# Causal mask added on VectorE while it takes the row minimum, with the transposes three steps behind the scores

## Chip, core and metric

The kernel runs on one core of a Trainium2 chip. The metric is device time in microseconds (us) of one launch; lower is better. The core has a matrix engine (TensorE, "PE" in the profile; its weight loads are "PEld"), VectorE ("DVE"), ScalarE ("ACT"), GpSimd ("POOL") and SyncE ("SP"), which here only issues DMAs. Matrix products land in PSUM, everything else lives in SBUF.

## What is computed

One block with a layer norm, causal attention with 16 heads of 64, a mixture of 64 experts with three experts per token, and a gated residual. x is 2 x 1024 x 128 in fp32.

```python
xn = layernorm(x)
q, k, v = (einsum('ahe,bce->bach', W, xn) for W in (W_Q, W_K, W_V))
scores = einsum('bach,baCh->bacC', k, q)            # rows come from k, columns from q
masked = where(tril(ones(n, n)), scores, -1e10)
attn = softmax(masked / sqrt(64))
s = einsum('aeh,bach->bce', W_O, einsum('bacC,baCh->bach', attn, v))
f = top3_experts(xn, gate_w, gate_b, w1, b1, w2, b2)
out = x + s * silu(f)
```

## The kernel before

**Items.** Heads are taken in 8 pairs. A pair has 32 items (`ITEMS`), numbered t: batch b (2), row tile i of 128 rows (0 to 7), head h of the pair (2). Item t of a batch with row tile i has n = 128(i + 1) columns, for only the lower triangle is computed. So items 0 and 1 are 128 columns wide, items 14 and 15 are 1024 wide, and item 16 starts again at 128 with the second batch. k is scaled by -1/8, so that the score tile holds minus the scaled score and softmax needs the row's minimum.

**One item** passes four engines. `scores(t)` on PE writes n columns into PSUM bank `ps_s[t % 2]` (L618 and L619, the high and low halves of a split into fp16 parts) and then adds the mask on the diagonal tile by one more product, `ident_b` by `mask` (L621). `minima(t)` on DVE takes the row minimum of that bank (L1047). `exponentials(t)` on ACT reads the same bank and writes exp(min - score) to `probs[t % 4]` with the row sum (L787). `transposes(t)` on PE turns each 128x128 tile of `probs` (L633), up to four of them into one of two banks `ps_t`. The last group of an item is copied to `probsT` by ACT (L806), and where i is 4 or more the first group of four is copied by DVE (L1062).

**Order.** Every engine runs a fixed program, step by step. At step s PE issues `scores(s)`, then `transposes(s - 2)`, then the uses of the table for that kind of pair; DVE issues `minima(s)`, the copy of item s - 2 and its part of the uses; ACT the exponential of s, the copy of s - 2 and its part. Steps 0 and 1 of a pair still transpose items 30 and 31 of the pair before. `scores(s)` waits until exponential s - 2 is done, because it has to free the bank. A transpose group waits until its `ps_t` bank, filled two groups earlier, was copied.

**Uses** are all the other products, in two banks `ps_m` that take turns: projections q, k and v of the next pair, `rsum` (row sums made wide, L661), `pv` (probabilities by v, L682), `out` (times W_O, L690), and the parts of the experts, `tok`, `up`, `hidT`, `down` (L697 to L714). `pv` of (batch 1, upper rows) belongs to the pair before and needs its item 31; its result is multiplied on DVE into `z_sb` (L1091), and `out` reads that. Tables exist for pair 0 (FIRST), pair 1 (SECOND), pairs 2 to 6 (MIDDLE, a loop), pair 7 (FINAL) and an end. The five Gelus of a pair run on ACT at step 2 (L872).

**Both ends.** Before the pairs there is a prologue with the layer norm. In pair 0 DVE also does the routing (`ROUTING`). At step 11 of pair 7 the last expert's result is made; 48 gathers on POOL (L551), the weighted sum of them on DVE and the output follow.

Of the kernel before, what the change touches and what calls it, by code (L numbers as in the profile page):

```python
# [55 lines left out]
E, CAP, HID, K = 64, 64, 512, 3  # L56
HB = HID // P
EPS = 1e-5
MASKED = 1e10 / 8
SCALE = -1.0 / 8  # L60
GRP = 4
W4 = GRP * P
QUARTERS = TILES // GRP
ITEMS = 2 * B * ROWS
MID_FFN, LAST_FFN = 5, 2
LAST = PAIRS - 1
SLOTS = 4
SPLIT_STEP = 19
PROLOGUE_USES = 6
PAST_END = 1 << 20  # L70
# [3 lines left out]
def row_tile(t):  # L74

    return t // (2 * ROWS), (t % (2 * ROWS)) // 2, t % 2


def chunk_plan():
# [9 lines left out]


MIDDLE = {
    1: [("rsum", 1, 1)], 2: [("pv", 1, 1)], 4: [("out", 1, 1), ("hidT", 0)], 5: [("q", 1, 0), ("q", 1, 1)],
    7: [("down", 0), ("hidT", 1)], 8: [("tok", 0)], 9: [("tok", 1), ("down", 1), ("hidT", 2)],
    10: [("hidT", 3)], 11: [("k", 1, 0), ("k", 1, 1)], 12: [("down", 2), ("down", 3)],
    13: [("hidT", 4), ("v", 1, 0)], 14: [("rsum", 0, 0), ("up", 0)], 15: [("pv", 0, 0)],
# [12 lines left out]
}  # L108

SECOND = {  # L110
    1: [("rsum", 1, 1)], 2: [("pv", 1, 1)], 4: [("out", 1, 1)], 5: [("q", 1, 0), ("q", 1, 1)],
    11: [("k", 1, 0), ("k", 1, 1)], 13: [("v", 1, 0)], 14: [("rsum", 0, 0)], 15: [("pv", 0, 0)],
    16: [("out", 0, 0), ("v", 1, 1)], 17: [("rsum", 0, 1)], 18: [("tok", 0)], 19: [("tok", 1), ("up", 0)],
# [55 lines left out]
def build(nc, x, wq, wk, wv, wo, gate_w, gate_b, w1, b1, w2, b2, out):  # L169
# [6 lines left out]
    with ExitStack() as ctx:  # L176
        def sb(name, shape, dt=F32):
            return ctx.enter_context(nc.sbuf_tensor(name, shape, dt))
# [4 lines left out]
        def sem(name):  # L183
            return ctx.enter_context(nc.semaphore(name))
# [5 lines left out]


        ident = sb("ident", [P, P])
        ident_b = sb("ident_b", [P, P], BF16)
        mask = sb("mask", [P, P], BF16)
        earlier = sb("earlier", [P, P], BF16)
        ones_b = sb("ones_b", [P, P], BF16)
        iota_e = sb("iota_e", [P, E])

        xn = sb("xn", [P, TILES, D])
        xT_hl = sb("xT_hl", [P, 2, B * S], F16)  # L200
# [38 lines left out]
        gate_sum = sb("gate_sum", [P, TILES, 1])  # L239
        to_slot = sb("to_slot", [P, TILES * K], U32)  # L240
        from_slot = sb("from_slot", [P, TILES * K], U32)

        hid_flat = hid[:, :, :].rearrange("p a b -> p (a b)")
        hot = w1_sb[:, :, :, :].rearrange("p a b c -> p (a b c)").rearrange("p (t k e) -> p t k e", t=TILES, k=K)
# [50 lines left out]
        stacked = [sem(f"stacked{b}") for b in range(B)]  # L295
        hi_ready = sem("hi_ready")
        scores_ready = sem("scores_ready")
        min_ready = sem("min_ready")
        exp_ready = sem("exp_ready")
        rec_made = sem("rec_made")  # L300
# [211 lines left out]
        @block.gpsimd  # L512
        def _(pool):
            def link(n, ins):
                ins.then_inc(pool_chain, 1)
                pool.wait_ge(pool_chain, n)

            pool.memset(ident[:, :], 0.0)
            pool.memset(ident_b[:, :], 0.0)
            pool.memset(mask[:, :], MASKED)  # L520
            pool.memset(earlier[:, :], 1.0)
            pool.memset(ones_b[:, :], 1.0)
            link(1, pool.memset(iota_e[:, :], 0.0))
            diagonal = dict(compare_op=ALU.not_equal, fill=1.0, base=0, pattern=[[-1, P]], channel_multiplier=1)
            above = dict(compare_op=ALU.is_gt, fill=0.0, base=0, pattern=[[1, P]], channel_multiplier=-1)
            pool.affine_select(out=ident[:, :], in_=ident[:, :], **diagonal)
            pool.affine_select(out=ident_b[:, :], in_=ident_b[:, :], **diagonal)
# [29 lines left out]
        def _(pe):  # L557
# [45 lines left out]
            def body(p, kind):  # L603
                steps = PLAN[kind][0]

                def scores(t):
                    b, i, h = row_tile(t)
                    if t % (ITEMS // 2) == 0:
                        pe.wait_ge(stacked[b], 192 * (p + 1))
                    if kind != "first" or t >= 2:  # L610
                        pe.wait_ge(exp_ready, p * ITEMS + t - 1)
                    rows = slice(P * i, P * i + P)
                    n = P * (i + 1)
                    for c in range(0, n, W4):
                        cols = slice(c, min(c + W4, n))
                        o = ps_s[t % 2][:, cols]
                        has_diagonal = cols.stop == n
                        pe.matmul(o, k_hh[b][:, h, rows], q_hl[b][:, h, cols], start=True, stop=False)  # L618
                        last = pe.matmul(o, k_ll[b][:, h, rows], q_hl[b][:, h, cols], start=False,  # L619
                                         stop=not has_diagonal)  # L620
                    last = pe.matmul(ps_s[t % 2][:, P * i:n], ident_b[:, :], mask[:, :], start=False, stop=True)  # L621
                    last.then_inc(scores_ready, 1)

                def transposes(p, t):
# [93 lines left out]
                for s in range(ITEMS):  # L718
                    if kind != "end":
                        scores(s)  # L720
                    if s < 2 and kind != "first":
                        transposes(p - 1, ITEMS - 2 + s)
                    if s >= 2 and kind != "end":
                        transposes(p, s - 2)
                    for use in steps.get(s, ()):
                        misc_use(use).then_inc(misc_ready, 1)

# [4 lines left out]
        def _(act):  # L732
# [42 lines left out]
            def body(p, kind):  # L775
                steps = PLAN[kind][0]

                def exponentials(t):
                    b, i, h = row_tile(t)
                    n = P * (i + 1)  # L780
                    act.wait_ge(min_ready, p * ITEMS + t + 1)
                    if t >= SLOTS:
                        act.wait_ge(t_ready, p * CHUNKS + CHUNK[t - SLOTS, row_tile(t - SLOTS)[1] // GRP] + 1)
                    elif kind != "first":
                        u = ITEMS + t - SLOTS
                        act.wait_ge(t_ready, (p - 1) * CHUNKS + CHUNK[u, 1] + 1)
                    act.activation(probs[:, t % SLOTS, 0:n], ps_s[t % 2][:, 0:n], ACT.Exp,  # L787
                                   bias=row_min[:, t % 4:t % 4 + 1], scale=-1.0,
                                   accum_out=row_sum[:, b, i, h, :]).then_inc(exp_ready, 1)

# [60 lines left out]
                for s in range(ITEMS):  # L851
                    if kind != "end":
                        exponentials(s)
                    if s < 2 and kind != "first":
                        chunk(p - 1, ITEMS - 2 + s)
                    if s >= 2 and kind != "end":
                        chunk(p, s - 2)
# [30 lines left out]
        def _(dve):  # L888
# [46 lines left out]
                                      ALU.subtract).then_inc(xT_low, 1)  # L935


            statistics(0)
            normalise(0)
            low_weights(0)  # L940
# [100 lines left out]
            def body(p, kind):  # L1041
                steps = PLAN[kind][0]

                def minima(t):
                    b, i, h = row_tile(t)
                    dve.wait_ge(scores_ready, p * ITEMS + t + 1)
                    dve.tensor_reduce(row_min[:, t % 4:t % 4 + 1], ps_s[t % 2][:, 0:P * (i + 1)], AX_X,  # L1047
                                      ALU.min).then_inc(min_ready, 1)

                def first_chunk(p, t):  # L1050

# [66 lines left out]
                for s in range(ITEMS):  # L1118
                    if kind != "end":
                        minima(s)  # L1120
                    if s < 2 and kind != "first":
                        first_chunk(p - 1, ITEMS - 2 + s)
                    if s >= 2 and kind != "end":
                        first_chunk(p, s - 2)
# [40 lines left out]
```

## Time and profile before

| | us |
|---|---|
| median of 3 runs | 685.04 (684.6 to 686.29) |
| the profiled execution, its own time | 685.96 |
| its span, first to last instruction | 684.1 |
| PE busy in the span | 630.0 (92%) |
| DVE busy | 442.8 (65%) |
| ACT busy | 436.3 (64%) |
| POOL busy | 100.4 (15%) |

A start-to-start distance on PE tells what a product costs there; its duration is longer, since products overlap in the array. In the profile a group "line engine operation, out<-in" has its busy time, the mean of one in ns, the idle time of the engine just before it and what ended that.

### The profile page before, as it was taken

What the parts mean: (1) busy time and instruction counts of PE and PEld (TensorE: products, weight loads), DVE (VectorE), ACT (ScalarE), POOL (GpSimd) and SP (SyncE); (2) the same over time, 40 slices, a digit from 0 to 9 for tenths busy, and PEclk for the clock granted to TensorE, in tenths of its full rate; (3) what the DMA queues carried; (4) which work ended last, traced back from release to release, by engine and by line L of the source; (5) the groups of instructions that cost most, each with busy time, mean ns of one, the idle gap of its engine ahead of it and who ended that gap; (6) DMA issues with size and microseconds to landing.
All of it is one profiled execution on the core that took longest, in us unless ns stands there. A gap on an engine that the chain in (4) does not pass through costs nothing.

```text
span 684.1 us, 15188 instructions
## 1 busy us (share of the span) xinstructions
PE 630.0 (92%) x4888; PEld 407.2 (60%) x4888; DVE 442.8 (65%) x834; ACT 436.3 (64%) x1032; POOL 100.4 (15%) x113
## 2 busy tenths in 40 slices
PE   4588999799999999999999999999999999998970
PEld 1555565465666666775667656775667656675540
DVE  7689474665747575665846665675846657366773
ACT  3465655664686658775687648865587656876540
POOL 2001777300000000000000000000000000017773
PEclk9989999999999999999999999999999999999995
DMA  3605941231814576057723477056732466226122
GB/s 97 210 2 128 317 104 40 52 105 54 221 39 103 162 194 183 7 138 214 204 80 90 143 190 213 4 142 182 194 123 59 138 195 184 76 74 166 51 63 76
DMA packets 66068, 85.82 MB, mean 125 GB/s; under 512 B 10280, under 2 KB 31164, under 8 KB 66032
## 3 DMA queue, kind: packets, MB, share of 16 engines
q1 hardware_dynamic: 62960, 80.84, 42.4%
q0 software_dynamic: 3072, 4.52, 2.4%
q8 instruction: 20, 0.33, 0.2%
q14 instruction: 16, 0.13, 0.1%
HBM read 53.54 MB, written 8.39 MB: 91 GB/s over the span
## 4 chain that ended last, share of the span: by engine, by line
PE 73%; DVE 9%; POOL 6%; issue 5%; ACT 3%; DMA 1%; SPq 1%; POOLq 0%; DVEq 0%; ACTq 0%
PE ps_m L682 16%; PE ps_t L633 15%; PE ps_s L618 8%; PE ps_s L619 7%; PE ps_m L701 5%; PE ps_m L714 5%; PE ps_m L575 5%; POOL w_sb L551 4%; PE ps_m L690 3%; PE ps_m L707 3%; DVE row_min L1047 3%; PE ps_m L579 2%; POOL b_sb L551 2%; PE ps_m L661 2%; PE ps_s L621 2%
## 5 line engine op out<-in xcount | busy, mean ns | idle before, releaser
L787 ACT ACTIVATE probs<-ps_s,row_min 128x128 f32<-128x128 f32 (+7 forms) x256 | 190.2, 743 | 206.9 <-DVE row_min L1047 203.3
L1047 DVE TENSOR_REDUCE row_min<-ps_s 128x1 f32<-128x128 f32 (+7 forms) x256 | 191.0, 753 | 59.0 <-PE ps_s L621 55.6
L633 PE MATMUL ps_t<-ident,probs 128*128 128x128 f32 x1152 | 177.6, 277 | 10.6 <-DVE probsT L1062 5.9
L633 PEld LDWEIGHTS ps_t<-ident,probs 128*128 128x128 f32 x1152 | 123.7, 141 | 34.8 <-ACT probsT L806 10.2
L618 PE MATMUL ps_s<-q_hl,k_hh 128*128 128x512 f16 (+3 forms) x384 | 126.8, 330 | 13.6 <-ACT probs L787 9.7
L682 PE MATMUL ps_m<-probsT,v_sb 128*64 128x512 f32 (+3 forms) x768 | 130.9, 490 | 0.3 <-ACT probsT L806 0.3
L619 PE MATMUL ps_s<-q_hl,k_ll 128*128 128x512 f16 (+3 forms) x384 | 120.7, 328 | 0.0
L806 ACT ACTIVATE probsT<-ps_t 128x128 f32<-128x128 f32 (+3 forms) x256 | 111.1, 434 | 2.6 <-PE ps_t L633 1.8
L551 POOL DMA_INDIRECT w_sb<-results_dram,from_slot x36 | 36.5, 1014 | 495.0 <-DMA results_dram<-y_sb 484.4
L682 PEld LDWEIGHTS ps_m<-probsT,v_sb 128*64 128x64 f32 x768 | 52.7, 137 | 77.7 <-issue 68.7
L1062 DVE COPY probsT<-ps_t 128x512 f32<-128x512 f32 x128 | 87.3, 682 | 6.2 <-PE ps_t L633 6.2
L922 DVE SCALAR_TENSOR_TENSOR parts<-ps_m,parts 128x512 f16<-128x512 f32 x64 | 42.1, 687 | 57.4 <-ACT parts L754 57.4
L618 PEld LDWEIGHTS ps_s<-q_hl,k_hh 128*128 128x128 f16 x384 | 38.0, 99 | 65.3 <-issue 24.1
L1091 DVE TENSOR_TENSOR z_sb<-ps_m,rec_rows 128x512 f32<-128x512 f32 x32 | 22.0, 688 | 67.5 <-PE ps_m L682 67.4
L621 PE MATMUL ps_s<-mask,ident_b 128*128 128x128 bf16 x256 | 56.3, 220 | 0.0
L542 POOL DMA_INDIRECT slots_dram<-xn,to_slot x48 | 46.9, 977 | 61.8 <-issue 61.8
L575 PE MATMUL ps_m<-xT_hl,w_hl 128*128 128x512 f16 x192 | 52.1, 403 | 1.7 <-DVE parts L922 1.0
L787 ACT ACTIVATION_READ_ACCUMULATOR probs<-ps_s,row_min 128x1 f32 x256 | 50.9, 199 | 0.0
L619 PEld LDWEIGHTS ps_s<-q_hl,k_ll 128*128 128x128 f16 x384 | 37.9, 99 | 20.3 <-issue 0.6
L754 ACT ACTIVATE parts<-ps_m 128x512 f16<-128x512 f32 x64 | 36.2, 603 | 6.1 <-PE ps_m L575 6.0
L690 PE MATMUL ps_m<-w_o,z_sb 128*128 128x128 f32 x256 | 34.3, 278 | 2.7 <-issue 2.7
L690 PEld LDWEIGHTS ps_m<-w_o,z_sb 128*128 128x128 f32 x256 | 30.9, 191 | 7.0 <-DVE tokT L1104 4.1
(94 smaller groups left out, 585.9 us busy)
## 6 DMA issues: line engine op xcount, KB each, us to landing
w_sb<-w_in SPq DMA_DIRECT2D x32, 512.0 KB, 3.6
w_sb<-w_in SPq DMA_DIRECT2D x64, 256.0 KB
q_hl<-parts SPq DMA_DIRECT2D x64, 128.0 KB
k_hh<-parts SPq DMA_DIRECT2D x64, 128.0 KB
k_ll<-parts SPq DMA_DIRECT2D x64, 128.0 KB
b_sb<-b_in SPq DMA_DIRECT2D x64, 128.0 KB, 3.6
slots_dram<-w_sb SPq DMA_DIRECT2D x4, 512.0 KB, 4.1
b_sb<-b_in SPq DMA_DIRECT2D x64, 32.0 KB
```

Source lines behind the costliest of these rows:

```text
L551: pool.indirect_dma_start(gathered[t // GRP][:, t % GRP, k, :], None, results, bass.IndirectOffsetOnAxis(ap=from_slot[:, n:n + 1], axis=0) ...
L575: last = pe.matmul(ps_m[bank][:, :], w, x[:, at:at + W4], start=(m == 0), stop=(m == 2))
L618: pe.matmul(o, k_hh[b][:, h, rows], q_hl[b][:, h, cols], start=True, stop=False)
L619: last = pe.matmul(o, k_ll[b][:, h, rows], q_hl[b][:, h, cols], start=False, stop=not has_diagonal)
L621: last = pe.matmul(ps_s[t % 2][:, P * i:n], ident_b[:, :], mask[:, :], start=False, stop=True)
L633: last = pe.transpose(ps_t[n % 2][:, P * (j % GRP):P * (j % GRP) + P], probs[:, t % SLOTS, P * j:P * j + P], ident[:, :])
L682: last = pe.matmul(o[DH * h:DH * h + DH, off:W4], v_sb[b][:, j, DH * h:DH * h + DH], probsT[g][:, h, j, off:W4], start=(j == 0), stop=(j = ...
L690: last = pe.matmul(o[:, P * i:P * i + P], z_sb[:, g, P * i:P * i + P], w_o[:, :], start=True, stop=True)
L787: act.activation(probs[:, t % SLOTS, 0:n], ps_s[t % 2][:, 0:n], ACT.Exp, bias=row_min[:, t % 4:t % 4 + 1], scale=-1.0, accum_out=row_sum[: ...
L806: act.activation(probsT[g][:, h, GRP * g:i + 1, P * (i % GRP):P * (i % GRP) + P], ps_t[n % 2][:, 0:P * m].rearrange("p (a b) -> p a b", b= ...
L1047: dve.tensor_reduce(row_min[:, t % 4:t % 4 + 1], ps_s[t % 2][:, 0:P * (i + 1)], AX_X, ALU.min).then_inc(min_ready, 1)
L1062: dve.tensor_copy(probsT[1][:, h, 0:GRP, P * (i % GRP):P * (i % GRP) + P], ps_t[n % 2][:, :].rearrange("p (a b) -> p a b", b=P)).then_inc( ...
```

## The change

The product with the mask is taken out of `scores`. The mask becomes a row `mask_row` of 1024 bf16 columns whose last 128 hold the triangle and whose rest is zero. `minima` becomes one fused operation that reads the score bank and the last n columns of `mask_row`, writes their sum to `probs[t % 4]` in SBUF and the row minimum to `row_min`. `exponentials` reads and writes `probs` in place. So `scores(s)` waits for minimum s - 2 where it waited for exponential s - 2, and the wait on the transposes of item t - 4 moves from ACT to DVE. Transposes and both copies run `LAG` = 3 steps behind, and in the tables MIDDLE and SECOND `pv` (1, 1) moves from step 2 to step 3. Small constants share memory with an expert's bias, and `ident_b` is gone.

```diff
-    1: [("rsum", 1, 1)], 2: [("pv", 1, 1)], 4: [("out", 1, 1), ("hidT", 0)], 5: [("q", 1, 0), ("q", 1, 1)],
+    1: [("rsum", 1, 1)], 3: [("pv", 1, 1)], 4: [("out", 1, 1), ("hidT", 0)], 5: [("q", 1, 0), ("q", 1, 1)],
...
-            pool.memset(ident_b[:, :], 0.0)
+            pool.memset(mask_row[:, 0:S - P], 0.0)
...
-                        pe.wait_ge(exp_ready, p * ITEMS + t - 1)
+                        pe.wait_ge(min_ready, p * ITEMS + t - 1)
...
-                        last = pe.matmul(o, k_ll[b][:, h, rows], q_hl[b][:, h, cols], start=False,
-                                         stop=not has_diagonal)
-                    last = pe.matmul(ps_s[t % 2][:, P * i:n], ident_b[:, :], mask[:, :], start=False, stop=True)
+                        last = pe.matmul(o, k_ll[b][:, h, rows], q_hl[b][:, h, cols], start=False, stop=True)
...
-                    if s < 2 and kind != "first":
-                        transposes(p - 1, ITEMS - 2 + s)
-                    if s >= 2 and kind != "end":
-                        transposes(p, s - 2)
+                    if s < LAG and kind != "first":
+                        transposes(p - 1, ITEMS - LAG + s)
+                    if s >= LAG and kind != "end":
+                        transposes(p, s - LAG)
...
-                    act.activation(probs[:, t % SLOTS, 0:n], ps_s[t % 2][:, 0:n], ACT.Exp,
+                    act.activation(probs[:, t % SLOTS, 0:n], probs[:, t % SLOTS, 0:n], ACT.Exp,
...
+                    n = P * (i + 1)
                     dve.wait_ge(scores_ready, p * ITEMS + t + 1)
-                    dve.tensor_reduce(row_min[:, t % 4:t % 4 + 1], ps_s[t % 2][:, 0:P * (i + 1)], AX_X,
-                                      ALU.min).then_inc(min_ready, 1)
+                    if t >= SLOTS:
+                        dve.wait_ge(t_ready, p * CHUNKS + CHUNK[t - SLOTS, row_tile(t - SLOTS)[1] // GRP] + 1)
...
+                    dve.tensor_tensor_reduce(out=probs[:, t % SLOTS, 0:n], in0=ps_s[t % 2][:, 0:n],
+                                             in1=mask_row[:, S - n:S], scale=1.0, scalar=LARGEST, op0=ALU.add,
+                                             op1=ALU.min, accum_out=row_min[:, t % 4:t % 4 + 1]
+                                             ).then_inc(min_ready, 1)
```

PE at the start of a pair of the loop, steps 0 to 3, before. L633 with x8 at the top is the transposes of item 30, the next one those of item 31, L661 is `rsum`, L633 alone is item 0, and L682 is the start of `pv` (1, 1):

```order
L621 MATMUL ps_s<-mask,ident_b 128x128
L633 MATMUL ps_t<-ident,probs 128x128 x8
...
L633 MATMUL ps_t<-ident,probs 128x128 x8
...
L661 MATMUL ps_m<-ident,rec_wide 128x128 x4
...
L618 MATMUL ps_s<-q_hl,k_hh 128x256
L619 MATMUL ps_s<-q_hl,k_ll 128x256
L621 MATMUL ps_s<-mask,ident_b 128x128
L631 REGISTER_ALU
L633 MATMUL ps_t<-ident,probs 128x128
...
L682 MATMUL ps_m<-probsT,v_sb 64x512 x10
```

The same place on PE now, where L634 x7 is item 29, the first x8 item 30, the second item 31, and L683 is `pv`:

```order
L622 MATMUL ps_s<-q_hl,k_ll 128x128
...
L634 MATMUL ps_t<-ident,probs 128x128 x7
...
L634 MATMUL ps_t<-ident,probs 128x128 x8
...
L662 MATMUL ps_m<-ident,rec_wide 128x128 x4
...
L634 MATMUL ps_t<-ident,probs 128x128 x8
...
L622 MATMUL ps_s<-q_hl,k_ll 128x256
...
L634 MATMUL ps_t<-ident,probs 128x128
...
L683 MATMUL ps_m<-probsT,v_sb 64x512 x10
```

Item 31 is now transposed after `rsum`, with one step fewer between it and the `pv` that needs it; and after `pv` only one score and one transpose stand before `out`, where there were two of each.

DVE in the same steps, now: the fused operation is two instructions, the pass and one that writes the minimum (L1051 twice), with a wait on a register instruction (L1048) ahead of it.

```order
L1048 REGISTER_ALU
L1051 ISA probs,row_min<-ps_s,mask_row 128x256
L1051 ISA row_min 128x1
L1067 REGISTER_ALU
L1068 COPY probsT<-ps_t 128x4x128
```

Before, one `TENSOR_REDUCE` stood there, and step 2 had no copy.

## Rows read from the trace of the kernel before

**Rows 1.** Page: PE's busy time and share, and in 40 slices.

```profile
PE 630.0 (92%) x4888; PEld 407.2 (60%) x4888; DVE 442.8 (65%) x834; ACT 436.3 (64%) x1032; POOL 100.4 (15%) x113
PE   4588999799999999999999999999999999998970
```

**Rows 2.** Busy by stretch: start:end, length, PE, PEld, DVE, ACT, POOL, clock, DMA share, GB/s.

```profile
30.00:67.00 37.00, 29.29 (x297) 18.90 (x297) 34.18 (x78) 19.80 (x52) 0.98 (x1) 0.91 0.21 48
...
340.15:418.45 78.30, 78.30 (x615) 50.82 (x614) 50.16 (x84) 54.27 (x130) 0.00 (x0) 1.00 0.51 140
```

**Rows 3.** Chain that ended last, its last 75 us: start, us, what.

```profile
609.20 1.53 DMA results_dram<-y_sb
...
673.56 2.51 DMA w_sb<-results_dram,from_slot
```

**Rows 4.** Groups by line and shape: busy us, mean ns; idle before, releasers.

```profile
L621 PE MATMUL ps_s<-mask,ident_b 128*128 128x128 bf16 x256 | 56.3, 220 | 0.0
...
L787 ACT ACTIVATION_READ_ACCUMULATOR probs<-ps_s,row_min 128x1 f32 x256 | 50.9, 199 | 0.0
...
L1091 DVE TENSOR_TENSOR z_sb<-ps_m,rec_rows 128x512 f32<-128x512 f32 x32 | 22.0, 688 | 67.5 <-PE ps_m L682 67.4
L1047 DVE TENSOR_REDUCE row_min<-ps_s 128x1 f32<-128x512 f32 x32 | 20.9, 682 | 1.8 <-PE ps_s L621 1.7
...
L872 ACT ACTIVATE hid<-hid 128x512 f32<-128x512 f32 x32 | 17.4, 616 | 0.1
...
L1068 DVE RECIPROCAL row_rec<-row_sum 128x8 f32<-128x8 f32 x32 | 6.2, 193 | 0.1
...
L967 DVE MATCH_VALUE_LOAD b_sb<-b_sb,hid 128x8 f32 x16 | 1.1, 72 | 0.0
```

**Rows 5.** PE in order of time, start of pair 4: start, us, line, operation.

```profile
339.89 0.22 PE L621 MATMUL ps_s<-mask,ident_b 128*128 128x128 bf16 x1
339.95 1.26 PE L633 MATMUL ps_t<-ident,probs 128*128 128x128 f32 x8
...
343.38 5.81 PE L682 MATMUL ps_m<-probsT,v_sb 128*64 128x512 f32 x32
349.12 0.28 PE L618 MATMUL ps_s<-q_hl,k_hh 128*128 128x256 f16 x1
...
350.13 1.09 PE L690 MATMUL ps_m<-w_o,z_sb 128*128 128x128 f32 x8
...
357.54 0.61 PE L633 MATMUL ps_t<-ident,probs 128*128 128x128 f32 x4
```

**Rows 6.** ACT in order of time, the same place.

```profile
338.91 1.12 ACT L787 ACTIVATE probs<-ps_s,row_min 128x1024 f32<-128x1024 f32 x1 [1.23 <-DVE row_min L1047]
...
340.01 0.48 ACT L806 ACTIVATE probsT<-ps_t 128x384 f32<-128x384 f32 x1
...
341.24 0.60 ACT L806 ACTIVATE probsT<-ps_t 128x512 f32<-128x512 f32 x1
...
342.60 0.59 ACT L806 ACTIVATE probsT<-ps_t 128x512 f32<-128x512 f32 x1
343.10 0.60 ACT L842 ACTIVATE rec_rows<-ps_m 128x512 f32<-128x512 f32 x1
343.83 0.48 ACT L787 ACTIVATE probs<-ps_s,row_min 128x256 f32<-128x256 f32 x1
...
344.30 0.27 ACT L806 ACTIVATE probsT<-ps_t 128x128 f32<-128x128 f32 x1
```

**Rows 7.** DVE in order of time, the same place.

```profile
337.65 1.23 DVE L1047 TENSOR_REDUCE row_min<-ps_s 128x1 f32<-128x1024 f32 x1 [0.32 <-PE ps_s L621]
...
349.24 0.69 DVE L1091 TENSOR_TENSOR z_sb<-ps_m,rec_rows 128x512 f32<-128x512 f32 x1 [5.44 <-PE ps_m L682]
```

**Rows 8.** Waits of PE from 28 to 67 us: total, times, longest.

```profile
PE ps_s L618 <- ACT probs L787: 6.9, 5, 3.1
```

**Rows 9.** Waits of PE from 67 to 140 us.

```profile
PE ps_s L618 <- ACT probs L787: 2.8, 4, 1.9
```

More of the change, by code:

```diff
@@ L59 @@
 MASKED = 1e10 / 8
+LARGEST = 3e38
 SCALE = -1.0 / 8
@@ L67 @@
 SLOTS = 4
+LAG = 3
 SPLIT_STEP = 19
@@ L110 @@
 SECOND = {
-    1: [("rsum", 1, 1)], 2: [("pv", 1, 1)], 4: [("out", 1, 1)], 5: [("q", 1, 0), ("q", 1, 1)],
+    1: [("rsum", 1, 1)], 3: [("pv", 1, 1)], 4: [("out", 1, 1)], 5: [("q", 1, 0), ("q", 1, 1)],
     11: [("k", 1, 0), ("k", 1, 1)], 13: [("v", 1, 0)], 14: [("rsum", 0, 0)], 15: [("pv", 0, 0)],
@@ L192, in build @@
         ident = sb("ident", [P, P])
[L193 to L197, printed above, removed]
+        mask_row = sb("mask_row", [P, S], BF16)
+        mask = mask_row[:, S - P:S]
         xn = sb("xn", [P, TILES, D])
@@ L241, in build @@
         from_slot = sb("from_slot", [P, TILES * K], U32)
+        b2_flat = b2_sb[:, :, :].rearrange("p a b -> p (a b)")
+        earlier = b2_flat[:, 0:64].bitcast(BF16)
+        ones_b = b2_flat[:, 64:128].bitcast(BF16)
+        iota_e = b2_flat[:, 128:128 + E]
         hid_flat = hid[:, :, :].rearrange("p a b -> p (a b)")
@@ L297, in build @@
         scores_ready = sem("scores_ready")
+        may_mask = sem("may_mask")
         min_ready = sem("min_ready")
@@ L526, in _ @@
             pool.affine_select(out=ident[:, :], in_=ident[:, :], **diagonal)
-            pool.affine_select(out=ident_b[:, :], in_=ident_b[:, :], **diagonal)
             pool.affine_select(out=mask[:, :], in_=mask[:, :], **above)
@@ L616, in scores @@
                         o = ps_s[t % 2][:, cols]
-                        has_diagonal = cols.stop == n
                         pe.matmul(o, k_hh[b][:, h, rows], q_hl[b][:, h, cols], start=True, stop=False)
-                        last = pe.matmul(o, k_ll[b][:, h, rows], q_hl[b][:, h, cols], start=False,
-                                         stop=not has_diagonal)
-                    last = pe.matmul(ps_s[t % 2][:, P * i:n], ident_b[:, :], mask[:, :], start=False, stop=True)
+                        last = pe.matmul(o, k_ll[b][:, h, rows], q_hl[b][:, h, cols], start=False, stop=True)
                     last.then_inc(scores_ready, 1)
@@ L781, in exponentials @@
                     act.wait_ge(min_ready, p * ITEMS + t + 1)
[L782 to L786, printed above, removed]
-                    act.activation(probs[:, t % SLOTS, 0:n], ps_s[t % 2][:, 0:n], ACT.Exp,
+                    act.activation(probs[:, t % SLOTS, 0:n], probs[:, t % SLOTS, 0:n], ACT.Exp,
                                    bias=row_min[:, t % 4:t % 4 + 1], scale=-1.0,
@@ L853, in body @@
                         exponentials(s)
[L854 to L857, printed above, removed]
+                    if s < LAG and kind != "first":
+                        chunk(p - 1, ITEMS - LAG + s)
+                    if s >= LAG and kind != "end":
+                        chunk(p, s - LAG)
                     if s == 0 and kind != "first":
@@ L935, in low_xT @@
                                       ALU.subtract).then_inc(xT_low, 1)
+            dve.wait_ge(consts, 1)
             statistics(0)
@@ L1045, in minima @@
                     b, i, h = row_tile(t)
+                    n = P * (i + 1)
                     dve.wait_ge(scores_ready, p * ITEMS + t + 1)
-                    dve.tensor_reduce(row_min[:, t % 4:t % 4 + 1], ps_s[t % 2][:, 0:P * (i + 1)], AX_X,
-                                      ALU.min).then_inc(min_ready, 1)
+                    if t >= SLOTS:
+                        dve.wait_ge(t_ready, p * CHUNKS + CHUNK[t - SLOTS, row_tile(t - SLOTS)[1] // GRP] + 1)
+                    elif kind != "first":
+                        dve.wait_ge(t_ready, (p - 1) * CHUNKS + CHUNK[ITEMS + t - SLOTS, 1] + 1)
+                    if kind == "mid":
+                        dve.sem_inc(may_mask, 1)
+                    dve.tensor_tensor_reduce(out=probs[:, t % SLOTS, 0:n], in0=ps_s[t % 2][:, 0:n],
+                                             in1=mask_row[:, S - n:S], scale=1.0, scalar=LARGEST, op0=ALU.add,
+                                             op1=ALU.min, accum_out=row_min[:, t % 4:t % 4 + 1]
+                                             ).then_inc(min_ready, 1)
                 def first_chunk(p, t):
@@ L1120, in body @@
                         minima(s)
[L1121 to L1124, printed above, removed]
+                    if s < LAG and kind != "first":
+                        first_chunk(p - 1, ITEMS - LAG + s)
+                    if s >= LAG and kind != "end":
+                        first_chunk(p, s - LAG)
                     if s == 0 and kind != "first":
```

## The prediction

> **What bounds the kernel now.** I read the busy shares first, then stretches, then the chain, then single steps. PE is busy 92% of the span, and its slices are full from the fourth on except one and the last two [rows 1]. A whole pair, from the first minimum of pair 4 to that of pair 5, takes 78.30 us and PE is busy in all of it, at full clock, while DVE and ACT are busy 50.16 and 54.27 us [rows 2]. So in the steady part time is PE's, and what PE no longer does comes off it, unless a wait takes its place. Two stretches differ. From 30 to 67 us, in pair 0 with the routing, DVE is busy 34.18 of 37 us and PE 29.29 [rows 2]: DVE sets the pace. And the chain that ended last leaves PE at the store of the last expert's result at 609.20 and comes back only after the gathers, at 673.56 [rows 3]. So what PE gains after step 11 of pair 7 is worth nothing.
>
> **The mask products.** One costs PE 0.06 us from its start to the next (339.89 to 339.95) [rows 5]; the 220 ns of its duration [rows 4] overlap its neighbours. To three digits I take 0.056, the middle of the neighbouring distances of 0.05 and 0.06. 7 pairs of 32 and 12 of pair 7 stand before the store: 236 x 0.056 = **13.2 us** less (11.8 to 14.2). The 16 in the DVE-bound stretch give nothing: 0.9 back.
>
> **The fused pass on DVE.** The trace has none. Its sources are PSUM and SBUF with an output in SBUF, as in L1091: 688 ns for 512 columns, against 682 for the minimum of 512 [rows 4]. So the pass itself is free to within 0.01 us, and I take that; the far bound, if it went twice over the columns, is another 0.68 us for 512. The second instruction, which writes the minimum, adds a. Bounds are the small DVE operations, 72 ns (MATCH_VALUE_LOAD) and 193 ns (RECIPROCAL) [rows 4]. It does no arithmetic over a row, which is nearest to the first: a = 0.07. In pair 0 that lies on the path 16 times: **+1.1 us** (to 3.1). In a steady pair 32a = 2.2 us lies in the 28 us in which DVE is idle, except at the pair's start, below.
>
> The Trainium skill (VectorE: DVE Perf Modes, section Two Vector instructions with no wait between them) says that an operation which also writes an accumulator is two instructions; by the ACT rows that pattern holds there, with a READ_ACCUMULATOR of 199 ns that moved ACT's next work by 0.1 us or less.
>
> **The exponential from SBUF.** An ACT pass over 512 columns takes 616 ns from SBUF (L872) [rows 4] and 0.60 from PSUM (L842) [rows 6]: +0.02 us each, on an engine with 24 us to spare in a pair. The skill (same page, section The TRN2 errata) gives 224 cycles fixed for SBUF and 172 for PSUM, 43 ns by its 1.2 GHz; this trace shows 16. By that figure the three exponentials at the pair's start would make it 0.1 us worse, 0.7 us in all.
>
> **Waits that go.** PE waited for an exponential before a score 6.9 us before 67 us and 2.8 us up to 140 us [rows 8, 9]; in pairs 2 to 6 it hardly does. The first lies in DVE's stretch and stays. Of the second, scores now wait for the minimum, an exponential (0.7 to 1 us) earlier: **-2.0 us** (0 to -2.8). With the lag, step 11 of pair 7 has item 8's transposes behind it and not item 9's, 5 x 0.11: **-0.55 us**; 0.11 is (0.61 - 0.28)/3 of the four at 357.54 [rows 5].
>
> **What the start of a pair costs (place A).** This is where I expect most of the loss. `pv` (1, 1) needs ACT's copy of item 31. Before, exponential 31 starts at 338.91, the copy of item 31 at 342.60, is done at 343.19, and `pv` starts at 343.38 [rows 5, 6]: the two meet, ACT has no slack. Now three more pieces stand ahead of that copy on ACT: the copy of item 30 (0.50, 342.60 to 343.10), `rec_rows` (0.50 back to back: its 0.60 less the overlap) and exponential 2 (0.47, 343.83 to 344.30), while item 29 in place of item 30 is a tile smaller (-0.1) [rows 6]. From exponential 31's start to the copy's end: 342.60 - 338.91 = 3.69, + 0.50 + 0.50 + 0.47 - 0.1 + 0.59 = 5.65. From the start of minimum 31 (337.65) [rows 7] it is 1.26 + a + 5.65, with 0.1 for exponential 2, which has its own minimum (and an a) to wait for: 7.1 to 7.2 us, against 343.38 - 337.65 = 5.73 before. PE has more to do in that time: 7 more transposes (0.77) and the score of item 3 (0.22), less three masks (0.17), 0.82. The rest is a wait, 7.15 - 5.73 - 0.82 = **0.6 us** at each of 6 pair starts (1 to 6), and 0.5 at that of pair 7, whose `pv` already stood at step 3: **+4.1 us** (0 to 9).
>
> **Behind pv (place B).** `out` needs `z_sb`. The score behind `pv` starts at 349.12, `z_sb` runs from 349.24 for 0.69 us [rows 5, 7], so it is ready 0.81 behind, seen about 0.05 later. `out` started 1.01 behind (350.13), covered by two scores, two masks and three transposes. Now one score (0.33) and one transpose (0.11) stand there: 0.86 - 0.44 = **0.4 us** at the same 6 starts: **+2.4 us** (0 to 3).
>
> The same lag at the start of the second batch (items 13 to 15) has no `pv` behind it, and `pv` (1, 0) at step 27 loses one step of slack: 0.15 us a pair for both, **+1.0 us** (0 to 3). Constants on POOL are longer by a memset, under the DMA of x that DVE waits for anyway: 0.
>
> **Sum.** -13.2 + 0.9 + 1.1 - 2.0 - 0.55 + 4.1 + 2.4 + 1.0 = **-6.25 us**. From the profiled execution's 685.96 that is 679.7; this execution lies 0.92 above the median of 685.04, so by the median **678.8 us**.
>
> **Rivals.**
>
> *The starts of pairs cost nothing.* PE had about 0.4 us of small waits of its own among the transposes there (eight take 1.26 us at 339.95 and need about 0.95) [rows 5], and may only trade them. Without A and B: 685.04 - 12.75 = 672.3 us. Against it: ACT's chain had no slack already. 0.18.
>
> *They cost twice as much.* The copies of three large items against small scores fall on both `ps_t` banks. A and B doubled: 685.3 us. 0.14.
>
> *Slower: the row step on DVE.* Let it be d longer per item than before, with the second instruction and with the wait that now sits on a register instruction ahead of it. With d = 0 the sum is -8.35 (a taken out: 16 times in pair 0, twice at 7 starts); each us of d costs 16 + 14 = 30, so d decides at **0.28 us**. From about 0.25 on it costs more, for in steps 28 to 31 DVE's own work (9.7 us by L1047, L1062 and the uses) nearly fills the step. d = 0.35 gives -8.35 + 10.5 + 2.8 = +5, **690 us**. For it: ACT's accumulator read is 199 ns [rows 4]. Against: that one overlaps. 0.16.
>
> *The pass takes two cycles for a column.* Then a pair has 24 us more on DVE (256 x 0.75 / 8): 50.2 + 24 + 2.2 = 76.4, as much as PE's 76.5, and its waits for `pv` (67.4 us in all, L1091) [rows 4] cannot be filled: 76 + 9 a pair, about 735 us. The Trainium skill (Vector Engine (DVE) Microarchitecture Reference, section Points that are easy to get wrong) has halved throughput for a related form with two SBUF sources that are not bf16; here one is PSUM and the other bf16, so the rule as stated does not reach it. 0.07.
>
> *It does not do what it says*: the program's order shows the mask products gone; no chance left for that.
>
> **Chances.** The forecast's own case, 675 to 681.5 us, has 0.45. Chances are 0.65 for faster by over 0.3% (2 us, about what a measurement can tell from no change), 0.13 within, 0.22 slower. The range runs from the first rival to the fourth's d = 0.35: 671.5 to 690; outside are the two-cycle pass and the tails.
>
> **What would show it.** Right: a pass of about 0.69 us for 512 columns and a second instruction under 0.1; PE without L621 and a pair of about 77.7 us (78.3 - 1.8 + 0.6 + 0.4 + 0.15); at a pair's start `pv` waiting on ACT's `probsT` and `out` waiting 0.3 to 0.5 us on `z_sb`; the last store of an expert's result near 603. Wrong: a row step of 0.25 us more, DVE without idle time in a pair, or pairs at 76.5 us with no such waits. A slow clock of PE in a new place would also upset it.

## The result, and the profile after

The changed kernel takes **704.32 us** (median of 4 runs, 702.65 to 705.48) against 685.15 us for the kernel before on the same chip (684.6 to 686.29): ratio 1.0276, 95% interval 1.0256 to 1.0296. It is 19.2 us slower. The forecast was 678.8 us and its range ended at 690. Sign and range both missed.

The page of the changed kernel, span, busy times, PE's slices and the two groups that the change made:

```profile
span 702.0 us, 15093 instructions
PE 630.9 (90%) x4632; PEld 397.4 (57%) x4632; DVE 444.9 (63%) x1090; ACT 445.1 (63%) x1032; POOL 101.3 (14%) x112
PE   4687998899999999999999999999999999998954
L783 ACT ACTIVATE probs<-probs,row_min 128x128 f32<-128x128 f32 (+7 forms) x256 | 198.2, 774 | 213.7 <-DVE row_min L1051 211.3
L1051 DVE CUSTOM_DVE_ANT_0 probs<-ps_s,mask_row 128x128 f32<-128x128 f32 (+7 forms) x256 | 192.0, 755 | 67.3 <-PE ps_s L622 57.6
```

PE has 256 matmuls fewer (4632 for 4888 in [rows 1]) and is busy as long as before (630.9 for 630.0). The records of matmuls overlap, so this sum says little; the waits say more. The same two stretches as in [rows 2], in the same columns:

```profile
30.00:67.00 37.00, 29.50 (x275) 18.10 (x273) 33.32 (x92) 19.53 (x51) 0.50 (x1) 0.83 0.20 47
345.71:427.44 81.73, 78.43 (x583) 49.58 (x581) 50.31 (x116) 55.43 (x131) 0.00 (x0) 1.00 0.47 133
```

In the first stretch the busy times are about as they were (the granted clock is 0.83 there, before 0.91), and pair 0 as a whole takes 75.12 us, before 75.33. The second stretch is one pair of the loop, and there the loss is: a pair takes 81.73 us, where it took 78.30, at the same full clock. PE was busy in all of it and now has 3.3 us idle. Measured from first minimum to first minimum, pairs 2 to 6 (the ones that the loop `Fori` runs) are 16.9 us longer together (391.5 before, 408.3 now), 3.4 each, of the 17.9 by which the span grew. Pair 1, written out in the code, became 1.0 us shorter, and pair 7 with the end 2.2 us longer. The store of the last expert's result, which the first gather on POOL waits for, comes 16.7 us later (the gather was at 611.63 before):

```profile
628.31 1.04 POOL L555 DMA_INDIRECT w_sb<-results_dram,from_slot  x1 [500.29 <-DMA results_dram<-y_sb]
```

PE's waits from 140 to 600 us (the second half of pair 1, pairs 2 to 6 and the start of pair 7; total, times, longest) show who holds it up:

```profile
PE ps_t L634 <- ACT probsT L802: 6.9, 15, 0.8
PE ps_t L634 <- DVE probsT L1068: 2.8, 10, 0.3
PE ps_m L691 <- DVE z_sb L1097: 1.7, 5, 0.3
PE ps_m L715 <- DVE parts L918: 1.4, 5, 0.3
PE ps_m L579 <- DVE parts L918: 1.0, 5, 0.2
PE ps_m L683 <- ACT rec_rows L838: 1.0, 6, 0.2
PE ps_m L683 <- ACT probsT L802: 0.9, 5, 0.2
```

All rows of that view sum to 17.4 us in 53 waits. Before, the same view had three rows, 1.4 us in all:

```profile
PE ps_m L701 <- DVE parts L922: 0.6, 1, 0.6
PE ps_t L633 <- ACT probsT L806: 0.5, 1, 0.5
PE ps_m L697 <- DVE parts L922: 0.3, 1, 0.3
```

Places A and B of the prediction are among them (L683 on ACT's `probsT`, L691 on `z_sb`), yet the largest row is another one: transposes that wait for ACT's copy of an earlier item.

The fused operation by shape:

```profile
L1051 DVE CUSTOM_DVE_ANT_0 probs<-ps_s,mask_row 128x512 f32<-128x512 f32 x32 | 21.1, 684 | 1.1 <-PE ps_s L622 1.1
L1051 DVE DVE_READ_ACCUMULATOR2_ANT row_min<- 128x1 f32 x256 | 21.2, 83 | 0.0
L783 ACT ACTIVATE probs<-probs,row_min 128x512 f32<-128x512 f32 x32 | 23.0, 718 | 23.8 <-DVE row_min L1051 23.8
```

The pass takes 684 ns for 512 columns, where the minimum alone took 682 [rows 4], and its second instruction 83 ns. Neither explains a loss. What does is in the start of the pass. Item 31 of a loop pair, last score product and pass:

```profile
424.30 0.38 PE L622 MATMUL ps_s<-q_hl,k_ll 128*128 128x512 f16 x1
...
424.96 1.22 DVE L1051 CUSTOM_DVE_ANT_0 probs<-ps_s,mask_row 128x1024 f32<-128x1024 f32 x1 [0.43 <-PE ps_s L622]
```

The score product ends at 424.68 and the pass starts at 424.96, 0.28 us later on an idle DVE. Before, the mask product ended at 337.61 (337.39 and 0.22) and the minimum started at 337.65 [rows 7]. Over the loop's pairs, taking each pass before which DVE was idle (74 of 160), that distance is 276 ns in the mean; before it was 37 ns. In pair 1 of the changed kernel itself it is 37 ns:

```profile
104.19 0.22 PE L622 MATMUL ps_s<-q_hl,k_ll 128*128 128x128 f16 x1
...
104.45 0.29 DVE L1051 CUSTOM_DVE_ANT_0 probs<-ps_s,mask_row 128x128 f32<-128x128 f32 x1 [0.62 <-PE ps_s L622]
```

The item has two waits, on the scores and on the transposes of item t - 4. In pair 1 both values are constants: in the trace the wait on the scores stands on the pass, and the other, where it is there at all, on a semaphore instruction ahead of it. In the loop the values depend on `p`, and the pass carries no wait. The wait on the scores has gone to the register instruction that computes the value for the other, and the other stands on an increment of a semaphore, `may_mask`, for which nothing waits. The change adds that increment in the loop only. DVE's instructions of one item of the loop, as the trace has them:

```
L1044 ALU_OP (a register instruction)
L1046 ALU_OP [waits scores_ready]
L1050 EVENT_SEMAPHORE [waits t_ready, increments may_mask]
L1051 CUSTOM_DVE_ANT_0 probs<-ps_s,mask_row
L1051 DVE_READ_ACCUMULATOR2_ANT row_min
```

In the same 74 items, the register instruction at L1046 starts 41 ns after the score product's end, the increment 87 ns after that, and the pass another 148 ns later. In the loop before, the one wait stood on the `TENSOR_REDUCE` itself.

### The profile page after: what moved, and what is told of

It is laid out like the page before. It is cut to its first block, busy times and chain, and to the rows that moved or that the text cites. A ratio compares the mean times of both kernels' runs of the same rounds, so it can differ in the third digit from the quotient of the medians.

```text
span 702.0 us, 15093 instructions
## 1 busy us (share of the span) xinstructions
PE 630.9 (90%) x4632; PEld 397.4 (57%) x4632; DVE 444.9 (63%) x1090; ACT 445.1 (63%) x1032; POOL 101.3 (14%) x112
## 4 chain that ended last, share of the span: by engine, by line
PE 64%; issue 10%; DVE 9%; ACT 9%; SPq 1%; DMA 0%; ACTq 0%; DVEq 0%
PE ps_m L683 18%; PE ps_t L634 12%; PE ps_s L621 6%; PE ps_s L622 5%; PE ps_m L715 5%; PE ps_m L702 5%; PE ps_m L691 4%; ACT probs L783 4%; ACT probsT L802 3%; DVE probs L1051 2%; PE ps_m L579 2%; PE ps_m L708 2%; PE ps_m L583 2%; DVE probsT L1068 2%; PE ps_m L662 1%
## 5 line engine op out<-in xcount | busy, mean ns | idle before, releaser
L783 ACT ACTIVATE probs<-probs,row_min 128x128 f32<-128x128 f32 (+7 forms) x256 | 198.2, 774 | 213.7 <-DVE row_min L1051 211.3
L1051 DVE CUSTOM_DVE_ANT_0 probs<-ps_s,mask_row 128x128 f32<-128x128 f32 (+7 forms) x256 | 192.0, 755 | 67.3 <-PE ps_s L622 57.6
L634 PE MATMUL ps_t<-ident,probs 128*128 128x128 f32 x1152 | 182.0, 279 | 25.6 <-ACT probsT L802 12.7
L634 PEld LDWEIGHTS ps_t<-ident,probs 128*128 128x128 f32 x1152 | 133.2, 141 | 67.3 <-ACT probsT L802 21.3
L683 PE MATMUL ps_m<-probsT,v_sb 128*64 128x512 f32 (+3 forms) x768 | 132.8, 495 | 9.1 <-issue 7.1
L802 ACT ACTIVATE probsT<-ps_t 128x128 f32<-128x128 f32 (+3 forms) x256 | 107.6, 420 | 2.3 <-PE ps_t L634 2.1
L683 PEld LDWEIGHTS ps_m<-probsT,v_sb 128*64 128x64 f32 x768 | 53.9, 138 | 87.8 <-issue 76.2
L783 ACT ACTIVATION_READ_ACCUMULATOR probs<-probs,row_min 128x1 f32 x256 | 48.4, 189 | 0.0
L691 PE MATMUL ps_m<-w_o,z_sb 128*128 128x128 f32 x256 | 35.2, 282 | 2.9 <-DVE z_sb L1097 1.7
L691 PEld LDWEIGHTS ps_m<-w_o,z_sb 128*128 128x128 f32 x256 | 30.9, 191 | 9.6 <-issue 4.8
L702 PE MATMUL ps_m<-w_sb,tokT 128*64 128x512 f32 x128 | 34.5, 617 | 1.0 <-DVE parts L918 0.9
```

What stands on the lines that cost most here:

```text
L634: last = pe.transpose(ps_t[n % 2][:, P * (j % GRP):P * (j % GRP) + P], probs[:, t % SLOTS, P * j:P * j + P], ident[:, :])
L683: last = pe.matmul(o[DH * h:DH * h + DH, off:W4], v_sb[b][:, j, DH * h:DH * h + DH], probsT[g][:, h, j, off:W4], start=(j == 0), stop=(j = ...
L691: last = pe.matmul(o[:, P * i:P * i + P], z_sb[:, g, P * i:P * i + P], w_o[:, :], start=True, stop=True)
L702: last = pe.matmul(o[64 * i:64 * i + 64, :], tokT[:, e % 2, 64 * i:64 * i + 64], w1_sb[:, e % 3, i, :], start=True, stop=True)
L783: act.activation(probs[:, t % SLOTS, 0:n], probs[:, t % SLOTS, 0:n], ACT.Exp, bias=row_min[:, t % 4:t % 4 + 1], scale=-1.0, accum_out=row_ ...
L802: act.activation(probsT[g][:, h, GRP * g:i + 1, P * (i % GRP):P * (i % GRP) + P], ps_t[n % 2][:, 0:P * m].rearrange("p (a b) -> p a b", b= ...
```

## The experiments

Two causes were possible: the lag (places A and B, and what else it delays) and the step of a row on DVE, rival 3 of the prediction. The rival to both was that the fused pass itself does the harm. Differences between two runs below are differences of their medians.

**Each half alone, the mask alone, and ScalarE's order.** `e1` keeps the fused pass and takes the lag back; `e2` does the opposite.

```diff
-LAG = 3
+LAG = 2
...
-    1: [("rsum", 1, 1)], 3: [("pv", 1, 1)], 4: [("out", 1, 1), ("hidT", 0)], 5: [("q", 1, 0), ("q", 1, 1)],
+    1: [("rsum", 1, 1)], 2: [("pv", 1, 1)], 4: [("out", 1, 1), ("hidT", 0)], 5: [("q", 1, 0), ("q", 1, 1)],
```

> The changed kernel with the lag back at 2 steps (pv of batch 1, upper rows, back at step 2); mask in the fused pass, exponential in place, scores waiting for the minimum, all as changed. Theory L (the added time comes from the lag): the mask products' 13 us come off, about 1.3 us come back in pair 0 for the second DVE instruction and 1 to 2 us at the pair starts, so about 675 us (672 to 679). Rival R (it comes from the longer row step, minimum plus accumulator read plus exponential from SBUF, in the copy chain): still slower than before, 693 to 703 us.

Measured: 689.55 us, ratio 1.0066 (1.0049 to 1.0082). The fused pass without the lag is still slower than before, not faster; a loop pair takes 78.98 us. The result lies between the two ranges: the lag is most of the loss, and not all.

`e2` is the kernel before with the same lag:

```diff
+LAG = 3
...
-                    if s < 2 and kind != "first":
-                        transposes(p - 1, ITEMS - 2 + s)
-                    if s >= 2 and kind != "end":
-                        transposes(p, s - 2)
+                    if s < LAG and kind != "first":
+                        transposes(p - 1, ITEMS - LAG + s)
+                    if s >= LAG and kind != "end":
+                        transposes(p, s - LAG)
```

> The kernel before with the lag at 3 steps and pv of batch 1, upper rows, at step 3; mask still by a product on TensorE. Theory L: TensorE has 0.056 us more work per step to cover the same waits, so slower than before by 17 to 30 us: 702 to 715 us. Rival R: the lag alone costs what I had foreseen at pair starts, 7 us: 688 to 694 us.

Measured: 699.73 us, ratio 1.0228 (1.0207 to 1.0248). The lag alone costs 14.7 us; from `e1` to the changed kernel it costs 14.8. It does not depend on the fused pass. That is less than the first theory asked for and twice what the prediction had.

`e3` is the kernel before without the mask product, so it computes attention without the causal triangle:

```diff
-                        last = pe.matmul(o, k_ll[b][:, h, rows], q_hl[b][:, h, cols], start=False,
-                                         stop=not has_diagonal)
-                    last = pe.matmul(ps_s[t % 2][:, P * i:n], ident_b[:, :], mask[:, :], start=False, stop=True)
+                        last = pe.matmul(o, k_ll[b][:, h, rows], q_hl[b][:, h, cols], start=False, stop=True)
```

> The kernel before with the mask product left out and nothing in its place, so the upper part of the diagonal tiles is not masked. It shows what the product was worth on TensorE. Both theories: 0.056 us each for the 220 to 236 that lie on the path, 672 to 674 us. If the time stayed at 680 or more, the other engines would already be close behind TensorE, and that would speak for R.

Measured: 678.42 us, ratio 0.9899 (0.9879 to 0.9918). The products are worth 6.6 us when nothing takes their place, half of the 12.3 (13.2 less 0.9) in the sum. A loop pair falls from 78.3 to 77.0 us, 1.3 where 32 x 0.056 is 1.8.

Another part of the shortfall has nothing to do with PE. The store of the last expert's result takes longer to land in `e3` than before. First the row before, then `e3`'s:

```profile
609.20 1.53 DMA results_dram<-y_sb
```

```profile
599.67 3.11 DMA results_dram<-y_sb
```

The first gather waits for this landing, so 1.6 us are lost here. The same transfer takes 3.30 us in `e1` and 3.63 in `e6`; in every other run, the changed kernel included, the first gather starts as soon after the last result as it does before. Why it takes longer in those three runs is open.

`e4` changes nothing but the order on ScalarE: in each step the copy of the item that is `LAG` behind is issued ahead of the exponential.

```diff
                 for s in range(ITEMS):
-                    if kind != "end":
-                        exponentials(s)
                     if s < LAG and kind != "first":
...
                         chunk(p, s - LAG)
+                    if kind != "end":
+                        exponentials(s)
```

> The changed kernel with one swap in ScalarE's order: at each step the copy of the item three steps back stands ahead of the exponential instead of behind it. Theory L in the form that the copy is queued behind an exponential that has to wait for its own score and minimum: the waits of transposes for ScalarE's copy (about 3.5 us a pair) go, 680 to 690 us. If the waits are a matter of how large the transposed items are against the two banks, or of DVE's copies: 698 us or more.

Measured: 686.54 us, ratio 1.0021 (1.001 to 1.0033). That is 17.8 us less than the changed kernel, nearly all of its loss. So ScalarE's order is where most of the loss sits: a copy that PE's transposes wait for stands behind an exponential that itself waits for DVE. Step 11 of the pair that follows the one above, in the changed kernel, shows it:

```profile
452.02 0.94 ACT L783 ACTIVATE probs<-probs,row_min 128x768 f32<-128x768 f32 x1 [0.53 <-DVE row_min L1051]
...
452.96 0.57 ACT L802 ACTIVATE probsT<-ps_t 128x512 f32<-128x512 f32 x1
```

```profile
452.15 0.60 PE L634 MATMUL ps_t<-ident,probs 128*128 128x128 f32 x4
453.58 0.33 PE L634 MATMUL ps_t<-ident,probs 128*128 128x128 f32 x1 [0.84 <-ACT probsT L802]
```

The last transpose of item 8 needs the bank that ACT's copy of item 7 (452.96 to 453.53) has to empty, and that copy follows exponential 10. PE is idle for 0.84 us. Before, item 8's five transposes ran through at 439.96:

```profile
439.96 0.71 PE L633 MATMUL ps_t<-ident,probs 128*128 128x128 f32 x5
```

**The wait on an instruction of its own.** In `e5` DVE's pairs 2 to 6 are written out, so that all values are constants. In its trace the pass carries the wait on the scores again, and the wait on the transposes stands on a semaphore instruction ahead of it. The increment of `may_mask` goes too, so `e5` doesn't tell its share from that of the wait.

```diff
-                    if kind == "mid":
-                        dve.sem_inc(may_mask, 1)
...
-            iterations(dve, body)
+            body(0, "first")
+            body(1, "second")
+            for pair in range(FIRST_MID, LAST):
+                body(pair, "mid")
+            body(LAST, "last")
+            body(PAIRS, "end")
```

> The changed kernel, with VectorE's program of pairs 2 to 6 written out instead of looped, so that the fused pass can carry its own two waits as constants and the semaphore instruction ahead of it falls away; all other engines still loop. Theory W: in the loop the pass starts 276 ns after the last score product instead of 37 ns, since the wait sits on an instruction of its own; with that gone the 5 loop pairs lose about 2.4 us each from their 81.7: 692 us (688 to 695), and the start comes back to 37 ns. Rival X (the row chain is longer because the exponential from SBUF takes 31 ns more): 700 to 705 us.

Measured: 696.0 us, ratio 1.0152 (1.0126 to 1.0178), 8.3 us less than the changed kernel, where 9 to 16 were expected. The distance from score to pass in the loop's pairs is 37 ns again. Item 31 in `e5`:

```profile
419.15 0.38 PE L622 MATMUL ps_s<-q_hl,k_ll 128*128 128x512 f16 x1
```

```profile
419.57 1.23 DVE L1049 CUSTOM_DVE_ANT_0 probs<-ps_s,mask_row 128x1024 f32<-128x1024 f32 x1 [0.27 <-PE ps_s L622]
```

From the last score product to the pass it is 0.42 us, where the changed kernel had 0.66 (424.30 to 424.96).

`e6` is `e1` written out in the same way, and `e7` is `e4` written out.

> The same writing out, in the kernel with the fused mask but the lag at 2. Theory W: loop pairs of 77.2 to 77.6 us in place of 78.98, so 681 to 683 us, faster than the kernel before. Rival X: 687 to 690 us, no change.

Measured: 681.91 us, ratio 0.9951 (0.9933 to 0.9969), 7.6 us less than `e1`. This is the fused pass without the lag and with the scores' wait on the pass, and it is faster than before by 3.2 us.

> The same writing out, in the changed kernel (lag 3) with ScalarE's copy ahead of its exponential. Theory W: loop pairs of 77.3 to 78 us in place of 78.80, so 679 to 683 us. Rival X: 685 to 688 us.

Measured: 681.52 us, ratio 0.9942 (0.9925 to 0.9959), 5.0 us less than `e4`.

The control is the kernel before with DVE's loop written out.

> The control: the kernel before with VectorE's pairs 2 to 6 written out, nothing else. Its minimum carries its wait in the loop too and starts 37 ns after the score. Theory W: no change, 684 to 686.5 us. If writing out were worth something by itself (fewer register instructions on VectorE): 682 us or less.

Measured: 685.86 us, ratio 1.0017 (1.0006 to 1.0028). Writing the loop out gives nothing by itself, so the 5.0 to 8.3 us are what stands between the score and the pass.

PE's waits from 140 to 600 us go the same way, though they account for a part of the time only: `e2`'s pairs 2 to 6 are 11.2 us longer than before and its waits 5.9. All rows of the view sum to 17.4 us in the changed kernel, 7.7 in `e5`, 7.3 in `e2`, 2.2 in `e6` and 1.4 in the kernel before. Its `ps_t` row on ACT in `e5` and in `e6`:

```profile
PE ps_t L634 <- ACT probsT L802: 3.0, 5, 0.6
```

```profile
PE ps_t L634 <- ACT probsT L802: 0.7, 1, 0.7
```

**The best version.** `e8` is `e6` with the copy ahead of the exponential: no lag, constant waits, `e4`'s edit.

> Fused mask, lag 2, VectorE's loop written out with constant waits, and ScalarE's copy ahead of its exponential. Theory L2 (a copy that stands behind the exponential of its step waits for that step's score and minimum, at any lag): the 0.77 us a pair in which transposes still wait for ScalarE's copy fall away: 676 to 679 us. Rival: at lag 2 the exponential is needed two steps later and now stands behind the transposes of its own step, so new waits of scores or transposes take its place: 682 us or more.

Measured: **675.12 us, ratio 0.9852 (0.9838 to 0.9865)**, 9.9 us faster than the kernel before and 29.2 than the changed one. Its loop pairs take 77.49 us, as in `e6` (77.41); what it gains on `e6` lies in pair 1 (77.44 to 73.92) and in pair 7 with what follows (111.56 to 108.92). That was not where it was looked for. In pair 7, 2.1 of the 2.6 us are the store of the last result, which lands in 1.54 us in `e8` and in 3.63 in `e6`, so that part is not shown to be the swap's. Between 67 and 140 us, mostly pair 1, PE's wait for ACT's `probsT` fell from 2.5 us to 0.3. Why the loop's pairs gain nothing is open. Its first gather:

```profile
600.90 1.04 POOL L555 DMA_INDIRECT w_sb<-results_dram,from_slot  x1 [473.95 <-DMA results_dram<-y_sb]
```

The same edit on the kernel before:

> The kernel before (mask product, lag 2) with ScalarE's copy ahead of its exponential, nothing else. It tells how much of the fastest version's 9.9 us belongs to that swap alone. Theory: here scores wait for the exponential itself, which the swap delays, and TensorE has hardly any wait for copies left to give back (0.2 us a pair): 683 to 687 us. If the swap alone gives the gain: 678 us or less.

Measured: 685.78 us, ratio 1.001 (1.0001 to 1.0019). It gives nothing in all: pair 1 is 2.9 us shorter (78.97 to 76.04), and pairs 2 to 6 are 0.7 longer each. PE's waits from 140 to 600 us in it:

```profile
PE ps_s L618 <- ACT probs L787: 2.2, 10, 0.2
PE ps_t L633 <- DVE probsT L1062: 1.2, 6, 0.3
```

Before, a score waits for the exponential of two items earlier, so an exponential that gives way to a copy holds PE up at the score. With the fused pass the score waits for the pass alone, this row is gone, and the swap costs a loop pair no more than 0.1 us (`e6` to `e8`). My reading is that this is the use of the fused pass: it lets ScalarE take the copy first and keep what that gives in pair 1.

**Place B by itself.** `out` (1, 1) goes from step 4 to step 5, in `e10` on `e7` and in `e12` on the changed kernel:

```diff
-    1: [("rsum", 1, 1)], 3: [("pv", 1, 1)], 4: [("out", 1, 1), ("hidT", 0)], 5: [("q", 1, 0), ("q", 1, 1)],
+    1: [("rsum", 1, 1)], 3: [("pv", 1, 1)], 4: [("hidT", 0)], 5: [("out", 1, 1), ("q", 1, 0), ("q", 1, 1)],
...
-          ("end", 4): [("sum", 3), ("finish", 3)]}
+          ("end", 5): [("sum", 3), ("finish", 3)]}
```

> Lag 3, ScalarE's copy first, constant waits, and the output product of batch 1, upper rows, one step later (step 5, behind two scores and two transposes), in pairs 1 to 6. The wait for z_sb (0.56 us) at six pair starts goes: 681.5 - 3.3 = 678 us (677 to 680). If other waits at the pair start take it over, 681 us.

Measured: 679.12 us, ratio 0.9919 (0.9905 to 0.9932), 2.4 us less than `e7`. `e7`'s own runs spread from 679.48 to 682.7 us, so this difference is the least certain one here.

> The changed kernel with only that output product moved to step 5. It measures place B of the prediction by itself: its wait is 0.49 us at each of six starts in the profile, so 3 us less than the changed kernel's 704.3: 701.3 us (700 to 702.5). If the wait is only traded for the next, 703.5 to 704.5 us.

Measured: 699.31 us, ratio 1.022 (1.0204 to 1.0235), 5.0 us less than the changed kernel. Place B is real and of the size forecast in `e10`; on the changed kernel it is worth twice that.

The runs as a sum (medians, with the kernel before at 685.15):

| step | from, to | us |
|---|---|---|
| fused pass, the scores' wait on it, no lag | before, `e6` | -3.2 |
| lag | `e6`, `e5` | +14.1 |
| the scores' wait off the pass and the increment, in the loop | `e5`, after | +8.3 |
| all | before, after | +19.2 |

The lag was 14.7 and 14.8 in the other two pairings, the wait 7.6 and 5.0, so the lag's part hardly depends on the fused pass or on the wait; it does depend on ScalarE's order. The longer landing of the last store in `e6` moves 2.1 us between the first two rows: without it the fused pass would be worth more and the lag cost more. With the copy first it costs 6.4 (`e8`, `e7`), and place B is 2.4 of that.

## Why the prediction was wrong

**What held.** DVE's pass at 0.69 us for 512 columns and a second instruction under 0.1: 684 and 83 ns. The rival with two cycles for a column falls with that. In pair 0, where DVE sets the pace, the length hardly moved. Places A and B are where the prediction put them. In the pair shown:

```profile
431.79 0.58 ACT L802 ACTIVATE probsT<-ps_t 128x512 f32<-128x512 f32 x1
```

```profile
432.42 5.81 PE L683 MATMUL ps_m<-probsT,v_sb 128*64 128x512 f32 x32 [0.18 <-ACT probsT L802]
438.15 0.34 PE L621 MATMUL ps_s<-q_hl,k_hh 128*128 128x384 f16 x1
...
439.10 1.15 PE L691 MATMUL ps_m<-w_o,z_sb 128*128 128x128 f32 x8 [0.33 <-DVE z_sb L1097]
```

From pass 31 at 424.96 to `pv` at 432.42 it is 7.46 us, forecast 7.15, before 5.73. PE's waits in that stretch sum to 0.8 us, 0.6 of them at transposes and 0.2 at `pv`; the forecast was 0.6. No run takes place A out by itself. `out` starts 0.95 behind the score, forecast 0.86.

**The step that failed first: "The mask products ... 13.2 us".** It multiplied the distance between two starts by 236. `e3` gives 6.6 us. The distance is right (56 ns in the median of all the mask products), and the slots are gone: in `e3` the transposes start 216 ns after the last score product of 512 columns, before 272. But a slot that is gone did not all come off the time. A loop pair gave 1.3 us back and not 1.8, 2.6 us in all, and which waits took that, no run tells. The longer landing of the last store is another 1.6. 5.7 us of the miss.

**"Waits that go: -2.0".** `e6` differs from `e3` in the fused pass, the second instruction, the exponential from SBUF and a score that waits for the pass. The sum had +1.1 and -2.0 for them; it is +3.5 (681.91 - 678.42). 4.4 us of the miss, in one piece: what each of the four has of it was not separated. The -2.0 was to come from pair 1, and `e6`'s pair 1 is 0.3 us longer than `e3`'s (77.44 and 77.18): from 67 to 140 us PE waits 1.3 us less before a score, and 0.9 more for ACT's `probsT`. Of the 3.5, 2.0 lie in the loop's pairs and 0.5 in the last store. The exponential may be a part of it: 718 ns for 512 columns against 689 before, 1150 against 1115 for 1024, so +0.03 us each, and the prediction took 0.02. The Trainium skill (VectorE: DVE Perf Modes, section The TRN2 errata) has a fixed cost for a source in SBUF; from its cycles that is an estimate of 43 ns more than for PSUM, and the trace agrees that it doesn't grow in proportion to the columns and that it is more than 16 ns, and puts it lower: 29 to 35 ns at seven of the eight widths (31 at 128 columns, 35 at 1024) and 21 at 640.

**The terms of the lag: +4.1, +2.4, +1.0, -0.55, together +7.0.** The runs give 14.1 to 14.8. Only the starts of pairs were costed, and place B was of its size (2.4 in `e10`). The step left out is the sentence in which the lag "has no `pv` behind it", as if only a `pv` could wait: at step 11 transposes wait 0.84 us for a copy, and such waits come three times in a loop pair (6.9 us in 15). The place of that copy on ScalarE, behind the exponential, is more than half of it: with the copy ahead the lag costs 6.4 us (`e8`, `e7`) in place of 14.1. 7.1 us of the miss; the late store in `e6` hides another 2.1.

**Rival 3, "the wait that now sits on a register instruction".** It was named, at 0.16, and its sum was wrong: it shared d between the second instruction and the wait, counted 2 of 32 items at the start of a pair, and set the break-even at 0.28 us. The pass starts 0.24 us later (276 - 37 ns) in the loop, which is about the 0.25 us that the prediction itself named as a sign of being wrong. By that sum it would cost 5 x 2 x 0.24 = 2.4 us. It costs 8.3 in this kernel, 7.6 without the lag and 5.0 with the copy first. My reading is that every item whose pass starts on an idle DVE hands the delay to its exponential, and through ACT's order to the copies behind it; that the cost is smallest with the copy first speaks for it, and no run shows it directly. 8.3 us of the miss.

5.7 + 4.4 + 7.1 + 8.3 = 25.5, against 19.2 + 6.25 = 25.4 between forecast and result. In this sum the store's 1.6, 0.5 and -2.1 cancel.

## What to carry to other kernels

Before a second wait is added ahead of an operation in a loop, look at which instruction each wait ends up on, and what stands between it and the operation. Here the wait that came last stood on a register instruction, with a semaphore increment behind it, and the operation started 0.24 us later. When work is moved a step behind, list every queue that it shares and what it now stands behind there, in each step and not only where a big consumer is near; the order within a step on the shared engine can be worth more than the change (17.8 us). The slot of a removed instruction can promise too much: here the run that leaves the mask products out, with nothing in their place, gave half of the largest term. When two versions are compared, look also at the transfers at the end: one that landed up to 2.1 us later was counted as the effect of an edit.

## What had not been expected of the hardware

- With the wait on a register instruction, and a semaphore increment between it and the pass, the pass started 276 ns after the score product's end; with the wait on the pass itself, 37 ns. Both instructions are short (40 and 21 ns), but from the register instruction's start to the increment's it is 87 ns and from there to the pass 148. No run leaves the increment out alone, so what each of the two costs is open.
- The fused add and minimum with an output of all columns is as fast as the minimum alone (684 and 682 ns for 512 columns, 1223 ns for 1024), and the instruction that writes the minimum takes 83 ns but lets the next one start beside it: at 426.11 both start.

```profile
426.11 0.08 DVE L1051 DVE_READ_ACCUMULATOR2_ANT row_min<- 128x1 f32 x1
426.11 0.69 DVE L1068 COPY probsT<-ps_t 128x512 f32<-128x512 f32 x1
```

- The exponential from SBUF takes 21 to 35 ns more than from PSUM on the same columns, where the rows of two other functions had given 16 ns in the prediction.
